# Moving the expert-weight loads to ScalarE's DMA queue, spreading the parameter loads, and reordering the last two chunks of a perceiver kernel

## The chip, the cores and the metric

The kernel runs on one core of one Trainium2 chip. The metric is the device time of one execution in microseconds (us); a kernel's figure is the median of its runs. TensorE (PE) does the matmuls, ScalarE (ACT) the exponentials and some copies, VectorE (DVE) and GpSimd (POOL) the other elementwise work. Two queues issue DMAs: SyncE's (SP) and, at the very start only, ScalarE's.

## The reference, cut to what matters

128 latent rows `x` of width 256 attend to 12,544 context rows, then go through a causal attention without softmax and a top-1 mixture of eight experts:

```python
x = x + xattn(layernorm(x), ctx, ctx, Wq, Wk, Wv, Wo, bo)   # 16 heads of 16, softmax over 12544 keys
x = x + attn(layernorm(x), W1, b1, W2, b2)                  # kqv = x @ W1 + b1; causal, no softmax
x = x + ffn(layernorm(x), wg, w1, w2)                       # top-1 gate, 8 experts: relu(x w1[e]) w2[e]
```

Nearly all of the time goes into the first line; the last two take the end of the kernel.

## The kernel before, in words

The context is cut into 49 chunks of 256 keys (CH, NCH). For each chunk `chunks` (L304) calls one *body* on every engine: nine bodies written out (0 to 8, HEAD), then eight passes of a loop that holds four bodies (chunks 9 to 40), then eight bodies written out (41 to 48, TAIL). A body is a pipeline stage: while PE scores chunk c, it projects the keys of chunk c+2 and the values of chunk c+1. In the text "body c" is PE's work from the scores of chunk c to the scores of the next chunk.

One body on each engine:

- **PE** (`pe_pass`, L656): scores 0 and 1 of chunk c (quarter i is a half of the keys by a half of the heads), part 0 of the projections, scores 2, part 1 of the projections, scores 3, then the weighted sums (`pe_weighted`, L524) 2 and 3 of chunk c-1 and 0 and 1 of chunk c. Scores 0 wait for the chunk's stacked keys (`pe_scores`, L511); part 0 waits for DVE's `k_lo` and `v_ready`, since both share one bank of PSUM with the next product.
- **ACT** (`act_pass`, L751): exponential 0, exponential 1, `ctx_hi` of chunk c+3, exponential 2, `k_hi` of chunk c+2, exponential 3. An exponential (`act_weights`, L709) waits for its scores and for the weighted sum that last read its buffer: quarters 0 and 1 have one buffer each for all chunks, quarters 2 and 3 one for odd and one for even chunks.
- **DVE** (`dve_pass`, L854): `v_st` of chunk c+1, `k_lo` of chunk c+2, then in some bodies one step of `dve_centring` (means taken off the bias rows and off the columns of Wo and W2; six steps, in bodies 3 to 8) and half a split of an expert's megabyte into a high and a low part (`dve_experts`, L876). Centring step 0 waits for all ten parameter loads (`pro("rows")`, L896).
- **SP** (`sp_pass`, L390) issues DMAs, in order: the two copies of `k_hi` and the one of `k_lo` that stack the keys of chunk c+2 (L324), the context of chunk c+5 (L319), then parameter loads: `weight_loads` (L337) in bodies 0 to 2, and the megabyte loads of expert weights into `stage`: `down_load` (L356) in bodies 1, 5, 41 and 45 (`DOWN_AT`, L360) and `expert_load` (L351) in the first body of each pass of the loop. There is one `stage`, so a load needs the split before it to be finished; before, the order of SP's waits sees to that.

The order is written out by hand; nothing plans it. In the last two bodies (47 and 48) there is nothing left to project, and body 47 also does scores 0 and 1 of chunk 48. What follows chunk 48 is the normalisation, the second attention and the experts.

Of the kernel before, what the change touches and what calls it, by code (L numbers as in the profile page):

```python
# [30 lines left out]
P = 128  # L31
T = 128
D = 256
# [5 lines left out]
NCH = S // CH  # L39
KEYT = CH // P  # L40
RING = 4
AHEAD = 2
# [3 lines left out]
Q4 = 4  # L46
# [11 lines left out]
E = 8  # L58
# [46 lines left out]
def perceiver_kernel(nc, x, ctx_t, wq, wk, wv, wo, bo, w1, b1c, b1v, w2, b2, wg, m1, m2, consts, out):  # L105
    with ExitStack() as ctx:
# [230 lines left out]
        def weight_loads(sp, c):  # L337

            if c == 0:
                sp.dma_start(c_sb[:, EARLY:], consts[:, EARLY:]).then_inc(pro("rows"), 16)  # L340
                for dst, src in ((wo_sb[:, :, 0:D], wo), (w1_sb[:, :, :], w1), (w2_sb[:, :, 0:D], w2), (wg_sb[:, :, :], wg)):
                    sp.dma_start(dst, src).then_inc(pro("rows"), 16)
            if c == 1:
                sp.dma_start(b1_rows[::EW, :], b1c.rearrange("p c -> c p"), allow_slow_non_contiguous=True).then_inc(pro("rows"), 16)
                sp.dma_start(b2_t[:, :], b2.rearrange("o (e p) -> (o p) e", p=P), allow_slow_non_contiguous=True)\  # L345
                  .then_inc(pro("rows"), 16)
            if c == 2:
                for dst, src in ((bo_sb, bo), (b1v_sb, b1v), (b2_sb, b2)):
                    sp.dma_start(dst[:, 0:D], src.to_broadcast([P, D])).then_inc(pro("rows"), 16)

        def expert_load(sp, it):  # L351

# [9 lines left out]
        def sp_pass(sp, s, first):  # L362
            c = Chunk(0)
            if first:
                sp.dma_start(wk_f, wk).then_inc(pro("wk"), 16)
            load(sp, s, c, 0)
            if first:
                wq_once = wq.rearrange("p e (j s r) -> p e j s r", j=NPAIR, s=NSLOT)[:, :, :, 0, :]
                for e in range(KT):
                    sp.dma_start(wq_sb[:, e, :, :], wq_once[:, e, :, :]).then_inc(pro("wq"), 16)  # L370
            if first:
                sp.dma_start(wv_f, wv).then_inc(pro("wv"), 16)
            load(sp, s, c, 1)
            if first:
                sp.wait_ge(pro("kst_set"), 1)
                sp.wait_ge(pro("k_first"), 1)
                sp.dma_start(kst_first[0::STEP, :, :], k_first[:, :, :]).then_inc(pro("kst_first"), 16)
            load(sp, s, c, 2)
            if first:
                sp.wait_ge(pro("kst_set"), 4)  # L380
            stack_high(sp, s, c, 0)
            stack_low(sp, s, c, 0)
            load(sp, s, c, 3)
            stack_high(sp, s, c, 1)
            stack_low(sp, s, c, 1)
            load(sp, s, c, 4)
            if first:
                sp.wait_ge(pro("cleared"), CLEARED + 1)

            def body(c):  # L390
                if c.has(AHEAD):
                    stack_high(sp, s, c, AHEAD)
                    stack_low(sp, s, c, AHEAD)
                if c.has(AHEAD + 3):
                    load(sp, s, c, AHEAD + 3)
                if first and c.it is None:
                    weight_loads(sp, c.u)
                elif first and c.u == 1:
                    expert_load(sp, c.it)
                if first and c.it is None and c.u in DOWN_AT:  # L400
                    down_load(sp, DOWN_AT[c.u])
            chunks(sp, body)

        def pool_ctx_lo(pool, s, c, k):
# [220 lines left out]
        def pe_pass(pe, s, first):  # L625
# [30 lines left out]
            def body(c):  # L656
# [4 lines left out]
                if c.has(AHEAD):  # L661
                    pe_projections(pe, s, c, 0)
                    pe_scores(pe, s, c, 2)
                    pe_projections(pe, s, c, 1)
                    pe_scores(pe, s, c, 3)
                elif c.has(1):
                    for t in range(KEYT):
                        pe_values(pe, s, c, 1, t)
                    for i in (2, 3):
                        pe_scores(pe, s, c, i)  # L670
                if c.has(-1):
                    for i in (2, 3):
                        pe_weighted(pe, s, Chunk(c.u - 1, c.it), i)
# [1 line left out]
                    for i in (2, 3):  # L675
                        pe_scores(pe, s, c, i)
                for i in (0, 1):
                    if c.it is None and c.u == NCH - 2:
                        pe_scores(pe, s, Chunk(NCH - 1), i)
                    pe_weighted(pe, s, c, i)  # L680
            chunks(pe, body)
            for i in (2, 3):
# [26 lines left out]
        def act_weights(act, s, c, i):  # L709
            act.wait_ge(s("scores"), Q4 * c.n(0) + (i + 1))  # L710
            back = 1 if i < 2 else 2
            if c.has(-back):
                act.wait_ge(s("weighted"), Q4 * c.n(-back) + (i + 1))
            nc.scalar.activation(weights_of(c, i)[:, :], s_ps[i % 2][:, :], ACT.Exp).then_inc(s("weights"), 1)  # L714

        def act_pass(act, s, first):
# [34 lines left out]
            def body(c):  # L751
                for i in range(Q4):
                    act_weights(act, s, c, i)
                    if i == 1 and c.has(AHEAD + 1):
                        act_ctx_hi(act, s, c, AHEAD + 1)
                    if i == 2 and c.has(AHEAD):
                        act_keys(act, s, c, AHEAD)
# [61 lines left out]
        def dve_pass(dve, s, first):  # L819
# [34 lines left out]
            def body(c):  # L854
                if c.has(1):
                    dve_values(dve, s, c, 1)
                if c.has(AHEAD):
                    dve_keys(dve, s, c, AHEAD)
                if first and c.it is None and 3 <= c.u < HEAD:
                    dve_centring(dve, c.u - 3)  # L860
                if first:
                    dve_experts(dve, c)
            chunks(dve, body)
# [657 lines left out]
```

## Time and profile before

| | |
|---|---|
| median of 3 runs | 329.05 us (328.52 to 329.25) |
| the profiled execution | 330.3 us |
| its span, first to last instruction | 328.4 us |
| PE busy | 313.3 us, 95% of the span |
| ACT busy | 247.8 us, 75% |
| DVE busy | 149.3 us, 45% |
| mean granted TensorE clock | 0.994 of full speed |
| moved by DMA | 52.49 MB |

The profile is one execution, some 1.3 us above the median. Shares over the span say little here: PE is busy nearly always, so what can be won is where it is not, or where it runs at a lower clock. The rows for that come from stretches of a few microseconds, one body long.

### The profile page before, as it was taken

The page shows a single profiled execution, that of the slowest core. Times are in us where ns is not written, and L with a number is a line of the kernel's source. Part 1 is how long each engine was busy: PE and PEld are TensorE (multiplying, and loading weights), DVE is VectorE, ACT ScalarE, POOL GpSimd, SP SyncE. Part 2 cuts the span into 40 slices and gives each one's busy share as a digit, 9 for nine tenths or more (in the row PEclk, how much of TensorE's full clock was granted, in tenths as well). Part 3 has the DMA queues.
Part 4 walks back from the last instruction along what each step waited for, and adds up shares of the span by engine and source line. Part 5 has one row for each costly group of instructions (what it writes and reads, how often), then busy time and mean ns, then how long its engine had stood idle before and what let it go on. Part 6 is the DMA issues. An engine that isn't in the chain of part 4 may idle for free.

```text
span 328.4 us, 16998 instructions
## 1 busy us (share of the span) xinstructions
PE 313.3 (95%) x7412; PEld 264.9 (81%) x7412; DVE 149.3 (45%) x292; ACT 247.8 (75%) x321; POOL 66.6 (20%) x73
## 2 busy tenths in 40 slices
PE   8898889999899999999999999999999999989894
PEld 4687778888798988888888888888888888757462
DVE  7622186572451533634525427244245272634671
ACT  6596687898798989898889898988898988741130
POOL 7421113121121212121212121212121211002000
PEclk9999799999999999999999999999999999999999
DMA  6539745545527346455363373553633733409300
GB/s 184 161 93 288 240 137 192 185 130 189 185 83 262 105 132 236 134 185 178 109 255 112 125 242 125 166 197 118 243 124 117 257 115 96 151 2 365 151 2 23
DMA packets 35706, 52.49 MB, mean 160 GB/s; under 512 B 6740, under 2 KB 26964, under 8 KB 33620
## 3 DMA queue, kind: packets, MB, share of 16 engines
q1 hardware_dynamic: 35380, 51.76, 47.6%
q8 instruction: 28, 0.46, 0.6%
q10 hardware_dynamic: 288, 0.20, 0.2%
q14 instruction: 10, 0.08, 0.1%
HBM read 32.52 MB, written 0.13 MB: 99 GB/s over the span
## 4 chain that ended last, share of the span: by engine, by line
PE 84%; DVE 5%; DMA 3%; SPq 3%; issue 2%; ACT 2%; POOL 1%; DVEq 0%; ACTq 0%; POOLq 0%
PE k_ps L477 34%; PE o_ps L535 25%; PE s_ps L520 13%; DMA b_sb<-in_b 1%; DMA kst<-k_lo 1%; PE v_ps L484 1%; PE o_ps L622 1%; PE v_ps L1438 1%; SPq L324 1%; PE s_ps L1405 1%; ACT weights_f L714 1%; PE k_ps L1426 1%; SPq L345 1%; DVE m_hi L868 1%; PE k_ps L448 0%
## 5 line engine op out<-in xcount | busy, mean ns | idle before, releaser
L714 ACT ACTIVATE weights_f<-s_ps 128x1024 f32<-128x1024 f32 x196 | 196.1, 1028 | 42.0 <-PE s_ps L520 40.8
L772 DVE TENSOR_SCALAR v_st<-v_ps 128x512 f32<-128x512 f32 x49 | 33.9, 691 | 146.2 <-PE v_ps L484 143.2
L407 POOL TENSOR_TENSOR ctx_lo<-ctx_f,ctx_hi 128x512 f16<-128x512 f32 x49 | 57.2, 1166 | 207.9 <-ACT ctx_hi L690 205.9
L535 PE MATMUL o_ps<-weights_f,v_st 128*17 128x128 f32 x3136 | 96.2, 273 | 1.2 <-issue 1.0
L535 PEld LDWEIGHTS o_ps<-weights_f,v_st 128*17 128x17 f32 x3136 | 81.3, 97 | 7.1 <-issue 1.3
L477 PE MATMUL k_ps<-ctx_hi,wk_hi 64*128 64x256 f16 x376 | 72.2, 272 | 1.3 <-DVE k_lo L763 1.0
L520 PE MATMUL s_ps<-q_st,kst 64*128 64x128 f16 x1568 | 69.3, 217 | 3.1 <-DMA kst<-k_lo 3.0
L484 PE MATMUL v_ps<-wv_hi,ctx_hi 64*128 64x256 f16 x376 | 72.3, 272 | 0.0
L484 PE MATMUL v_ps<-wv_lo,ctx_hi 64*128 64x256 f16 x376 | 71.7, 271 | 0.0
L477 PE MATMUL k_ps<-ctx_hi,wk_lo 64*128 64x256 f16 x376 | 71.7, 271 | 0.0
L477 PE MATMUL k_ps<-ctx_lo,wk_hi 64*128 64x256 f16 x376 | 71.6, 271 | 0.0
L484 PE MATMUL v_ps<-wv_hi,ctx_lo 64*128 64x256 f16 x376 | 71.6, 271 | 0.0
L520 PEld LDWEIGHTS s_ps<-q_st,kst 64*128 64x128 f16 x1568 | 52.2, 94 | 17.1 <-issue 8.8
L477 PEld LDWEIGHTS k_ps<-ctx_lo,wk_hi 64*128 64x128 f16 x376 | 35.6, 95 | 4.6
L477 PEld LDWEIGHTS k_ps<-ctx_hi,wk_lo 64*128 64x128 f16 x376 | 35.7, 95 | 4.4
L484 PEld LDWEIGHTS v_ps<-wv_lo,ctx_hi 64*128 64x128 f16 x376 | 35.7, 95 | 0.1
L484 PEld LDWEIGHTS v_ps<-wv_hi,ctx_lo 64*128 64x128 f16 x376 | 35.6, 95 | 0.1
L763 DVE SCALAR_TENSOR_TENSOR k_lo<-k_ps,k_hi 128x512 f16<-128x512 f32 x49 | 33.8, 690 | 1.3
L477 PEld LDWEIGHTS k_ps<-ctx_hi,wk_hi 64*128 64x128 f16 x376 | 30.1, 95 | 4.4 <-issue 1.6
L871 DVE SCALAR_TENSOR_TENSOR m_lo<-stage,m_hi 128x512 f32 (+1 forms) x48 | 31.9, 706 | 2.2
L696 ACT ACTIVATE k_hi<-k_ps 128x512 f16<-128x512 f32 x49 | 29.8, 608 | 3.0 <-PE k_ps L448 1.3
L690 ACT ACTIVATE ctx_hi<-ctx_f 128x512 f16<-128x512 f32 x49 | 30.9, 631 | 0.2 <-DMA ctx_f<-in_ctx_t 0.2
(214 smaller groups left out, 194.6 us busy)
## 6 DMA issues: line engine op xcount, KB each, us to landing
ctx_f<-in_ctx_t SPq DMA_DIRECT2D x49, 256.0 KB, 2.8
kst<-k_hi SPq DMA_DIRECT2D x98, 128.0 KB, 2.1
stage<-in_m SPq DMA_DIRECT2D x12, 1024.0 KB, 5.5
kst<-k_lo SPq DMA_DIRECT2D x49, 128.0 KB, 2.1
m_sb<-in_m SPq DMA_DIRECT2D x4, 1024.0 KB, 7.9
w_sb<-in_w SPq DMA_DIRECT2D x1, 768.0 KB
stage<-in_wk SPq DMA_DIRECT2D x1, 256.0 KB, 2.9
wq_sb<-in_wq SPq DMA_DIRECT2D x2, 128.0 KB, 4.2
```

The costliest lines, as they stand in the source:

```text
L324: eng.dma_start(kst[c.ring(k)][slot::STEP, :, :], src[b][:, :, :]).then_inc(s(f"stack{b}"), 16)
L407: nc.gpsimd.tensor_tensor(ctx_lo[b][:, :, :], ctx_f[c.parity(k)][:, :, :], ctx_hi[b][:, :, :], ALU.subtract).then_inc(s("ctx_lo"), 1)
L477: return nc.tensor.matmul(k_ps3[:, m, :], w[rows, n % KT, m * P:(m + 1) * P], src[bk][rows, n % KT, :], start=(part == 0 and m == 0 and n ...
L484: return nc.tensor.matmul(v_ps3[:, t, :], src[bv][rows, n % KT, t * P:(t + 1) * P], w[rows, n % KT, :], start=(part == 0 and t == 0 and n ...
L520: mm = nc.tensor.matmul(s_ps[half][:, a * 512 + j * T:a * 512 + (j + 1) * T], kst[b][rows, p, key0:key0 + P], q_st[rows, p, :], start=True ...
L535: mm = nc.tensor.matmul(o_ps[half][PR * j:PR * j + VC, col:col + T], v_st[b][:, t, half * HH + h, :], weights_of(c, i)[:, w:w + T], start= ...
L690: nc.scalar.activation(ctx_hi[b][:, :, :], ctx_f[c.parity(k)][:, :, :], ACT.Copy).then_inc(s("ctx_hi"), 1)
L696: nc.scalar.activation(k_hi[c.parity(k)][:, :, :], k_ps3, ACT.Copy, scale=1.0 / GROWN)\
L714: nc.scalar.activation(weights_of(c, i)[:, :], s_ps[i % 2][:, :], ACT.Exp).then_inc(s("weights"), 1)
L763: nc.vector.scalar_tensor_tensor(out=k_lo[b][:, :, :], in0=k_ps3, scalar=1.0 / GROWN, in1=k_hi[b][:, :, :], op0=ALU.mult, op1=ALU.subtract ...
L772: nc.vector.tensor_scalar(v_st[b][:, :, :, 0:HD], v_ps3.rearrange("p t (h d) -> p t h d", h=H), 1.0 / GROWN, None, ALU.mult)\
L871: op = nc.vector.scalar_tensor_tensor(out=lo[:, a, :], in0=stage[:, a, :], scalar=GROWN, in1=hi[:, a, :], op0=ALU.mult, op1=ALU.subtract)
```

## The change

1. `weight_loads`: of the ten parameter loads, `wo` and the constants stay in SP's body 0. `w2`, `wg` and the three bias rows come in body 2, the two loads of single words (`b1_rows`, `b2_t`) in body 3, `w1` (768 KB) in body 4.
2. The twelve megabyte loads go from SP's queue to ACT's. ACT issues them right behind exponential 0 of a body: `down_load` in bodies 2, 6, 42 and 46, `expert_load` in the second body of each pass of the loop. Each now has its own wait for the split before it (for the first, that `k_lo` of chunk 2 is done, which stands for the last reader of what lay in `stage`).
3. `dve_centring`: six steps in bodies 5 (0 and 1), 6 (2 and 3), 7 and 8, in place of one each in bodies 3 to 8.
4. Body 47 on PE: after the scores, weighted 2 of chunk 46, weighted 0 of 47, scores 0 of 48, weighted 3 of 46, scores 1 of 48, weighted 1 of 47. Before: weighted 2 and 3 of 46, scores 0 of 48, weighted 0 of 47, scores 1 of 48, weighted 1 of 47. The counts that exponentials 0 and 3 of chunk 48 wait for follow this order.

```diff
--- before.py
+++ after.py
@@ -338,15 +338,18 @@
 
             if c == 0:
                 sp.dma_start(c_sb[:, EARLY:], consts[:, EARLY:]).then_inc(pro("rows"), 16)
-                for dst, src in ((wo_sb[:, :, 0:D], wo), (w1_sb[:, :, :], w1), (w2_sb[:, :, 0:D], w2), (wg_sb[:, :, :], wg)):
-                    sp.dma_start(dst, src).then_inc(pro("rows"), 16)
-            if c == 1:
+                sp.dma_start(wo_sb[:, :, 0:D], wo).then_inc(pro("rows"), 16)
+            if c == 2:
+                sp.dma_start(w2_sb[:, :, 0:D], w2).then_inc(pro("rows"), 16)
+                sp.dma_start(wg_sb[:, :, :], wg).then_inc(pro("rows"), 16)
+                for dst, src in ((bo_sb, bo), (b1v_sb, b1v), (b2_sb, b2)):
+                    sp.dma_start(dst[:, 0:D], src.to_broadcast([P, D])).then_inc(pro("rows"), 16)
+            if c == 3:
                 sp.dma_start(b1_rows[::EW, :], b1c.rearrange("p c -> c p"), allow_slow_non_contiguous=True).then_inc(pro("rows"), 16)
                 sp.dma_start(b2_t[:, :], b2.rearrange("o (e p) -> (o p) e", p=P), allow_slow_non_contiguous=True)\
                   .then_inc(pro("rows"), 16)
-            if c == 2:
-                for dst, src in ((bo_sb, bo), (b1v_sb, b1v), (b2_sb, b2)):
-                    sp.dma_start(dst[:, 0:D], src.to_broadcast([P, D])).then_inc(pro("rows"), 16)
+            if c == 4:
+                sp.dma_start(w1_sb[:, :, :], w1).then_inc(pro("rows"), 16)
 
         def expert_load(sp, it):
 
@@ -395,10 +398,6 @@
                     load(sp, s, c, AHEAD + 3)
                 if first and c.it is None:
                     weight_loads(sp, c.u)
-                elif first and c.u == 1:
-                    expert_load(sp, c.it)
-                if first and c.it is None and c.u in DOWN_AT:
-                    down_load(sp, DOWN_AT[c.u])
             chunks(sp, body)
 
         def pool_ctx_lo(pool, s, c, k):
@@ -668,6 +667,14 @@
                         pe_values(pe, s, c, 1, t)
                     for i in (2, 3):
                         pe_scores(pe, s, c, i)
+                if c.it is None and c.u == NCH - 2:
+                    pe_weighted(pe, s, Chunk(c.u - 1), 2)
+                    pe_weighted(pe, s, c, 0)
+                    pe_scores(pe, s, Chunk(NCH - 1), 0)
+                    pe_weighted(pe, s, Chunk(c.u - 1), 3)
+                    pe_scores(pe, s, Chunk(NCH - 1), 1)
+                    pe_weighted(pe, s, c, 1)
+                    return
                 if c.has(-1):
                     for i in (2, 3):
                         pe_weighted(pe, s, Chunk(c.u - 1, c.it), i)
@@ -675,8 +682,6 @@
                     for i in (2, 3):
                         pe_scores(pe, s, c, i)
                 for i in (0, 1):
-                    if c.it is None and c.u == NCH - 2:
-                        pe_scores(pe, s, Chunk(NCH - 1), i)
                     pe_weighted(pe, s, c, i)
             chunks(pe, body)
             for i in (2, 3):
@@ -709,7 +714,9 @@
         def act_weights(act, s, c, i):
             act.wait_ge(s("scores"), Q4 * c.n(0) + (i + 1))
             back = 1 if i < 2 else 2
-            if c.has(-back):
+            if c.it is None and c.u == NCH - 1 and i in (0, 3):
+                act.wait_ge(s("weighted"), Q4 * (NCH - 2) + (0, None, None, 1)[i])
+            elif c.has(-back):
                 act.wait_ge(s("weighted"), Q4 * c.n(-back) + (i + 1))
             nc.scalar.activation(weights_of(c, i)[:, :], s_ps[i % 2][:, :], ACT.Exp).then_inc(s("weights"), 1)
 
@@ -751,6 +758,16 @@
             def body(c):
                 for i in range(Q4):
                     act_weights(act, s, c, i)
+                    if first and i == 0 and c.it is None and c.u - 1 in DOWN_AT:
+                        n = DOWN_AT[c.u - 1]
+                        if n == 0:
+                            act.wait_ge(fast("k_lo"), AHEAD + 1)
+                        else:
+                            act.wait_ge(pro("split"), n if n < 2 else E + n)
+                        down_load(act, n)
+                    if first and i == 0 and c.it is not None and c.u == 2:
+                        act.wait_ge(pro("split"), c.it - HEAD // RING + 2)
+                        expert_load(act, c.it)
                     if i == 1 and c.has(AHEAD + 1):
                         act_ctx_hi(act, s, c, AHEAD + 1)
                     if i == 2 and c.has(AHEAD):
@@ -856,8 +873,9 @@
                     dve_values(dve, s, c, 1)
                 if c.has(AHEAD):
                     dve_keys(dve, s, c, AHEAD)
-                if first and c.it is None and 3 <= c.u < HEAD:
-                    dve_centring(dve, c.u - 3)
+                if first and c.it is None:
+                    for n in {5: (0, 1), 6: (2, 3), 7: (4,), 8: (5,)}.get(c.u, ()):
+                        dve_centring(dve, n)
                 if first:
                     dve_experts(dve, c)
             chunks(dve, body)
```

## Rows read from the trace of the kernel before

**Rows 1.** The page: busy us, share of the span and instructions of each engine.
```profile
PE 313.3 (95%) x7412; PEld 264.9 (81%) x7412; DVE 149.3 (45%) x292; ACT 247.8 (75%) x321; POOL 66.6 (20%) x73
```

**Rows 2.** Windows, one body or stall each: length, busy (instructions) per engine, PEclk, DMA share, GB/s.
```profile
25.82:31.39 5.57, 5.57 (x148) 4.89 (x144) 1.39 (x2) 4.77 (x6) 1.16 (x1) 1.00 0.95 294
31.39:34.00 2.61, 0.00 (x1) 0.00 (x0) 0.00 (x0) 0.00 (x0) 0.00 (x0) 1.00 0.62 155
34.00:41.16 7.16, 7.16 (x145) 5.91 (x146) 1.29 (x2) 4.99 (x6) 1.16 (x1) 0.76 0.88 276
41.16:46.66 5.50, 5.50 (x148) 4.89 (x145) 4.09 (x9) 4.77 (x6) 1.21 (x1) 1.00 0.51 150
46.66:53.38 6.72, 5.75 (x152) 5.14 (x149) 6.62 (x15) 5.00 (x6) 1.33 (x1) 1.00 0.34 112
...
80.99:87.86 6.87, 5.89 (x149) 4.98 (x150) 3.17 (x6) 4.77 (x6) 1.16 (x1) 1.00 0.69 232
```

**Rows 3.** PE's waits over the whole span: us in total, times, longest.
```profile
PE s_ps L520 <- DMA kst<-k_lo: 3.0, 2, 2.6
```

**Rows 4.** Timeline of SP's queue, 14 to 62 us: start, us, line, DMA.
```profile
24.80 1.21 SPq L342 DMA_DIRECT2D w_sb<-in_w  x2
...
26.69 2.21 SPq L324 DMA_DIRECT2D kst<-k_hi  x2
...
32.73 1.52 SPq L358 DMA_DIRECT2D stage<-in_m  x1
...
37.91 0.46 SPq L349 DMA_DIRECT2D b_sb<-in_b  x1
```

**Rows 5.** DMA issues from 23 to 34 us: median us from issue to landing stands last.
```profile
stage<-in_m SPq DMA_DIRECT2D x1, 1024.0 KB, 6.8
...
kst<-k_lo SPq DMA_DIRECT2D x1, 128.0 KB, 5.0
```

**Rows 6.** Timeline of DVE, 17 to 50 us; in brackets the idle time before and its releaser.
```profile
42.43 0.43 DVE L897 TENSOR_TENSOR x_bo<-x_sb,bo_sb 128x256 f32<-128x256 f32 x1 [1.94 <-DMA b_sb<-in_b]
```

**Rows 7.** Timeline: ACT's queue at the start, then PE and ACT in the steady loop.
```profile
1.19 0.45 ACTq L720 DMA_DIRECT2D c_sb<-in_consts  x1
...
213.30 1.05 ACT L714 ACTIVATE weights_f<-s_ps 128x1024 f32<-128x1024 f32 x1
214.65 0.62 PE L520 MATMUL s_ps<-q_st,kst 64*128 64x128 f16 x16
215.09 1.94 ACT L714 ACTIVATE weights_f<-s_ps 128x1024 f32<-128x1024 f32 x2 [0.73 <-PE s_ps L520]
```

**Rows 8.** The megabyte loads by line: ns of one issue (min/median/max), first and last start.
```profile
L354 SPq DMA_DIRECT2D stage<-in_m x8: 332/333/338, 78.3 to 232.8; - x8
...
L358 SPq DMA_DIRECT2D stage<-in_m x4: 447/928/1519, 32.7 to 276.7; - x4
```

**Rows 9.** The last two bodies: the chain's piece of DMA, then PE's and ACT's timeline.
```profile
280.58 4.44 DMA kst<-k_lo
...
285.07 0.40 PE L520 MATMUL s_ps<-q_st,kst 64*128 64x128 f16 x8 [0.37 <-DMA kst<-k_lo]
...
286.15 1.02 ACT L714 ACTIVATE weights_f<-s_ps 128x1024 f32<-128x1024 f32 x1 [1.08 <-PE o_ps L535]
```

**Rows 10.** Instruction fetches of queue 8 in the windows 71:72, 75:76 and 83:84.
```profile
q8 instruction: 1, 0.02, 7.5%
...
q8 instruction: 1, 0.02, 5.7%
...
q8 instruction: 1, 0.02, 6.0%
```

**Rows 11.** The same in 27:28 and 254:255, then the chain where body 42 begins.
```profile
q8 instruction: 1, 0.02, 8.3%
...
q8 instruction: 1, 0.02, 7.6%
...
253.26 0.55 PE s_ps L520 x16
```

## The prediction

> **What bounds the kernel now.** I read the page first: PE is busy for 95% of the span [rows 1], so a gain has to come from the few stretches in which PE stands still or is slow. Then the windows, one body each [rows 2]: an undisturbed body takes 5.50 us, with PE busy in all of it. Four windows are longer, and in them the reader is to see all that the change can touch. Ahead of body 3 PE does nothing for 2.61 us. Body 3 itself then takes 7.16 us with PE busy throughout at a granted clock of 0.76, so part of it ran at the lower of the two levels (1.2 in place of 2.4 GHz) after that stall. Body 5 takes 6.72 us, and DVE is busy for 6.62 of them. Body 11, the third body of the loop's first pass, takes 6.87. Last I asked what ended each. The list of PE's waits puts the 2.61 down to the stacked keys [rows 3], and SP's timeline shows why these were late: their copies were issued from 26.69 on, behind w1 and w2 at 24.80, and the megabyte went out at 32.73, ahead of the next stack [rows 4]; the last copy took 5.0 us to land [rows 5]. Body 5 is DVE's lateness: its first centring step waited 1.94 us for the last bias row [rows 6], issued at 37.91 [rows 4], and the split stood behind that.
>
> **The change, part by part.**
>
> *Spreading the loads* (w1, w2, wg, the two loads of single words and the megabyte no longer stand ahead of chunk 3's or chunk 4's stacks on SP). The two w loads and what followed them held SP from 24.80 to 26.69 [rows 4], so the stack of chunk 3 goes out 1.9 us sooner and its last copy at about 26.0 to 26.6 (three issues of 0.6). With the 5.0 us that this copy took under load [rows 5] it lands at 31.0 to 31.6; PE wants it at 31.39 [rows 2]. So the stall of 2.61 goes, and with it the slow clock, which came only behind the stall: 7.16 - 5.50 = 1.66. A cost remains if the copy takes as long as the megabyte that is now in flight beside it, 6.8 us [rows 5]: 26.0 + 6.8 = 32.8, 1.4 late. Bounds 0 and 1.4; I take 0, as the same copy in the same stretch is the nearest row. The stacks of chunks 4 to 6 have a whole body more to land in, and what now goes out in bodies 2 to 4 is what went out between 24 and 34 us before, spread over 15.
>
> *Centring moved to bodies 5 to 8.* It waits for all ten loads, the last of which is now w1. ACT's k_hi, which starts SP's turn, is done just before exponential 3, 4.1 us into a body (213.30, against a start of 214.65 - 5.50 [rows 7]). Four issues later w1 goes out, some 6.5 into body 4, which now begins at 31.39 + 5.50 = 36.9: at 43.4. Its landing is not shown. Between 5.0 and 6.8 us [rows 5] it is there at 48.4 to 50.2, and DVE, free for it some 4.9 into body 5 (47.3), waits 1.1 to 2.9 us. The wait of 1.94 cost PE 6.72 - 5.50 = 1.22 before [rows 2, 6], but with a split behind it in the same body, and body 5 now has none. Bounds 0 and 1.2; I take 0, and the 1.22 are won. If that cover (DVE's idle time until the next v_st, 3.4 us into a body) is too short, PE's next projection is what waits.
>
> *Twelve loads issued by ACT.* Each puts an issue between exponentials 0 and 1. ACT's own two issues took at most 0.45 us [rows 7], SP's between 0.33 and 1.52 [rows 8]. Behind the issue stand exponential 1, ctx_hi, exponential 2, k_hi and exponential 3, and behind these SP's stacks, DVE's k_lo and PE's next scores. Even wholly serial, 0.45 fits: exponential 3 ends at 214.35 and PE needs its bank only for the second half of the scores that begin at 214.65, some 0.3 later, so 0.6 us are free; ACT idles 0.73 before the next exponential [rows 7]. I take 0; the bounds are 0 and 12 x (1.52 - 0.6) = 11.0, of which a rival is made. The waits for splits are over by then: a split ends early in the next chunk's body, a load comes a whole body later. On SP twelve issues go, which stand behind no other work in the loop, where PE is full: 0.
>
> *Instruction fetches.* PE's window of 6.87 has a cause outside the kernel's own waits: its queue-8 fetches came near 71 and 75, 4 to 5 us apart, then only in the window 83:84 [rows 10], while the first loop load, issued at 78.3 [rows 8], was moving. So one due near 79.5 landed some 5.2 us behind that load's issue, and PE lost 6.87 - 5.50 = 1.37. ACT will issue this load 0.4 into body 10, which ends at 80.99 and so begins at 75.5: at 75.9, 2.4 sooner, and the fetch follows at about 81.1, late by 1.6 and not by 4. That loss goes. But two other loads now come just ahead of a fetch: the first at 25.82 + 0.4 = 26.2, with a fetch in 27:28, and that of body 42 at 253.26 + 0.4 = 253.7, with one in 254:255 [rows 11]. With the same 5.2 us each would be over 4 us late and cost what the other did or somewhat more; if the fetch gets in first, nothing. Each has bounds of 0 and 1.8. I take one of the two at 1.37, so the fetches come to 0 together.
>
> *The last two bodies.* ACT stands idle 1.08 us before exponential 0 of chunk 48, which waits for weighted 0 of chunk 47, which stood behind scores 0 of chunk 48, which waited 0.37 for a stack that landed 4.44 us after its issue [rows 9]. The new order puts that weighted sum ahead of the scores, and the megabyte leaves SP's queue. From there on ACT's four exponentials are the end of the chain. The gain is 0 if the stack still lands at 285.02 and the scores are all that counts, 1.08 at most; I take 0.8, because exponential 1 still has to wait for weighted 1 of chunk 47, now one product later.
>
> **The sum:** 2.61 + 1.66 + 1.22 + 0.80 = 6.29 us, fetches 0. The profiled execution of 330.3 would take 324.0; the median of 329.05, 1.25 below it, becomes 322.8. Two medians of this kernel can be told apart from some 0.2% (0.66 us).
>
> **The rivals.**
>
> *The engines, not the queue* (327.0). Between 25.82 and 31.39 the DMA engines are 0.95 busy [rows 2], and the early megabyte puts as many bytes in front of chunk 3's scores as w1 and w2 took away. Then the stack is as late as before, the stall of 2.61 and the 1.66 of slow clock stay, and 1.22 + 0.80 are left: 329.05 - 2.02 = 327.0. Against it: the stack's copies are now issued ahead of the megabyte, and after 31.39 the engines are only 0.62 busy while PE still waits. The Trainium skill, "DMA: Bandwidth & Descriptors", section "Issuing engines are not separate DMA queues", speaks for this rival: loads started by ACT and by SP interleave on the same 16 engines, and a second issuer saves only issue time; by that rule the 2.61 would mostly stay. The 0.62 is where the trace does not bear it out.
>
> *No new fetch is late* (321.4): the 1.37 of body 11 is won and nothing is paid. For it: both fetches are due within a microsecond of the load's issue. *Both are late* (325.0): 322.8 - 1.37 + 2 x 1.8.
>
> *ACT's issue is long* (slower, 333.8). If an issue on ACT takes as long as SP's longest for this load, 1.52 [rows 8], exponential 3 is 0.92 late against the slack of 0.6 taken off, twelve times: 11.0 us, and 329.05 - 6.29 + 11.0 = 333.8. It decides from an issue of 0.6 + 6.29/12 = 1.12 us on. For it: SP's four loads outside the loop have a median of 0.93. Against it: 0.33 in the loop and 0.45 on ACT's own queue.
>
> **How the numbers follow.** Forecast 0.50; no late fetch 0.18; both late 0.12; engines 0.10; long issue 0.05; something unseen, at any time from 325 to 329, 0.05. The range goes from the case without a late fetch and with a full 1.08 at the end (321.1) to both late (325.0), with a little for the spread of the runs: 321.0 to 325.2. It leaves out 0.20: the engines, the long issue, the unseen. Faster by over 0.2%: 0.93; within: 0.02; slower: 0.05.
>
> **What would show each step.** Body 3 at 5.5 us from 31.4 on, with a clock of 1.00 between 30 and 42, and PE's wait for kst under 0.5. DVE's wait for rows in body 5 without a PE window over 5.6 in bodies 5 to 8. ACT's bodies with a load as long as those without, and an ACT issue under 0.6. Body 11 at 5.5, and a body of 6.5 to 7.3 at 3 or 42 or 43 where a fetch was late. Exponential 0 of chunk 48 with less than 0.3 us of idle time before it. The forecast is wrong if PE still waits over 1.5 us for chunk 3's keys, or if loop bodies average over 5.6.

## The result and the profile after

The changed kernel takes 326.03 us (median of 4 runs, 325.11 to 330.65) against 329.1 beside it: a ratio of 0.9901, 95% interval 0.9876 to 0.9926. The direction was as forecast and the size was not: 322.8 had been predicted, and 326.03 is outside the range of 321.0 to 325.2. Executions over 1.5% slower than the fastest of their kernel are left out of the ratios and not of the medians; the 330.65 is one, and of the profiled executions below those of e7 and e15 are. The profiled execution took 326.03 with a span of 324.2, so it can be set against the 330.3 and 328.4 of before: 4.2 us of span gained, where the sum had 6.29.

The page's line of the engines, which answers to [rows 1]:

```profile
PE 310.7 (96%) x7412; PEld 263.5 (81%) x7412; DVE 147.8 (46%) x292; ACT 247.2 (76%) x321; POOL 66.1 (20%) x73
```

PE is busy 2.6 us less for the same instructions, some 1.6 of it from the slow clock that is gone. The other gains have to be idle time. The windows, one body or stall each, answer to [rows 2]:

```profile
25.55:31.14 5.59, 5.58 (x148) 4.90 (x144) 1.39 (x2) 4.77 (x6) 1.16 (x1) 1.00 0.88 300
31.14:32.12 0.98, 0.00 (x0) 0.00 (x0) 0.00 (x0) 0.00 (x0) 0.00 (x0) 1.00 0.94 303
32.12:37.70 5.58, 5.58 (x147) 4.97 (x148) 1.94 (x4) 4.77 (x6) 1.16 (x1) 1.00 0.68 209
...
43.21:48.70 5.49, 5.49 (x146) 4.88 (x148) 2.78 (x5) 4.77 (x6) 1.16 (x1) 1.00 0.70 231
48.70:55.20 6.50, 5.52 (x147) 4.85 (x146) 3.79 (x12) 4.77 (x6) 1.16 (x1) 1.00 0.91 321
...
71.80:78.07 6.27, 5.50 (x145) 4.83 (x145) 1.37 (x2) 4.77 (x6) 1.16 (x1) 1.00 0.85 285
78.07:83.64 5.57, 5.57 (x146) 5.04 (x148) 1.93 (x4) 4.77 (x6) 1.16 (x1) 1.00 0.38 112
```

The stall ahead of chunk 3 is down from 2.61 to 0.98, and body 3 behind it runs at a granted clock of 1.00 (5.58 us, 7.16 before). Body 5 is whole again (5.49, 6.72 before), and so is body 11 (5.57, 6.87 before). But bodies 6 and 10, undisturbed before, now end in stalls of 0.98 and 0.77, with the DMA engines 0.91 and 0.85 busy. What ended each stall: PE's waits (us in total, times, longest), and the DMA pieces of the chain (start, us).

```profile
PE s_ps L519 <- DMA kst<-k_lo: 3.7, 4, 1.0
```
```profile
25.48 6.60 DMA kst<-k_lo
48.85 6.30 DMA kst<-k_lo
71.84 6.11 DMA kst<-k_lo
271.91 5.59 DMA kst<-k_lo
```

[rows 3] had two such waits, 3.0 in all. Now there are four, ahead of chunks 3, 7, 11 and 47, and every one of these chunks has a megabyte issued by ACT some 0.2 to 0.5 us behind the issue of its last copy, or, at chunk 47, ahead of it (ACT's timeline):

```profile
26.00 1.02 ACT L721 ACTIVATE weights_f<-s_ps 128x1024 f32<-128x1024 f32 x1 [0.92 <-PE s_ps L519]
26.00 0.33 ACTq L361 DMA_DIRECT2D stage<-in_m  x1
26.91 1.02 ACT L721 ACTIVATE weights_f<-s_ps 128x1024 f32<-128x1024 f32 x1
...
49.09 0.35 ACTq L361 DMA_DIRECT2D stage<-in_m  x1
...
72.31 0.35 ACTq L357 DMA_DIRECT2D stage<-in_m  x1
...
271.44 0.34 ACTq L361 DMA_DIRECT2D stage<-in_m  x1
```

The same rows price the issue: it starts with exponential 0, lasts 0.33 to 0.35, and the two exponentials end 1.93 us after the first begins; in bodies without a load such a pair takes 1.94 (the row at 32.56). ACT is busy for 4.77 us of every body, with a load or without.

How the engines share the two queues is seen from windows over DMA, which count packets, MB and the share of 16 engines' time per queue (q1 is SP's, q10 ACT's). First chunk 11's megabyte, in 73.25:76.5:

```profile
q10 hardware_dynamic: 119, 0.97, 93.3%
q1 hardware_dynamic: 10, 0.01, 1.0%
```

and then the loop's next pass, in 94.75:96.5 and 96.5:99.25:

```profile
q1 hardware_dynamic: 408, 0.39, 66.9%
...
q10 hardware_dynamic: 115, 0.94, 91.8%
q1 hardware_dynamic: 24, 0.01, 1.4%
```

SP's queue nearly stands still in the first window while the megabyte moves, though its copies were issued earlier. In the second pass it does not matter, since the three copies had been moved (0.39 MB, 408 packets) by the time the load's packets came; there and in all later passes k_lo lands 2.1 to 2.2 us after its issue. In the first pass the issue of k_lo took 1.26 in place of 0.60 and ended at 73.10, the load's at 72.66: the load came first. The Trainium skill, "DMA: Bandwidth & Descriptors", section "Queues, rings and completion order", says that an engine takes turns between queues but finishes a whole packet of several descriptors of one before it goes to the next. If such a packet holds all that an engine has of the load (119 of the profile's packets over 16 engines, some 7 each), the first window agrees; no run here shows where one ends.

DVE waited longer than before for the last parameter load, now w1 ([rows 6] had 1.94), and at the end ACT's idle time before chunk 48 is down from 1.08 [rows 9] to 0.47:

```profile
51.23 0.43 DVE L915 TENSOR_TENSOR x_bo<-x_sb,bo_sb 128x256 f32<-128x256 f32 x1 [3.08 <-DMA w_sb<-in_w]
```
```profile
283.29 3.06 ACT L721 ACTIVATE weights_f<-s_ps 128x1024 f32<-128x1024 f32 x3 [0.47 <-PE o_ps L534]
```

### The profile page after: what moved, and what is told of

Same layout as the page of the kernel before. It is cut to its first block, busy times and chain, and to the rows that moved or that the text cites. A ratio compares the mean times of both kernels' runs of the same rounds, so it can differ in the third digit from the quotient of the medians.

```text
span 324.2 us, 17000 instructions
## 1 busy us (share of the span) xinstructions
PE 310.7 (96%) x7412; PEld 263.5 (81%) x7412; DVE 147.8 (46%) x292; ACT 247.2 (76%) x321; POOL 66.1 (20%) x73
## 4 chain that ended last, share of the span: by engine, by line
PE 80%; DMA 8%; ACT 4%; DVE 3%; issue 2%; SPq 2%; POOL 0%; ACTq 0%; DVEq 0%; POOLq 0%
PE k_ps L476 32%; PE o_ps L534 23%; PE s_ps L519 13%; DMA kst<-k_lo 8%; ACT weights_f L721 2%; SPq L324 2%; PE o_ps L621 1%; PE v_ps L1456 1%; PE v_ps L483 1%; PE s_ps L1423 1%; ACT k_hi L701 1%; PE k_ps L1444 1%; PE k_ps L447 0%; ACT ctx_hi L695 0%; PE v_ps L463 0%
## 5 line engine op out<-in xcount | busy, mean ns | idle before, releaser
L889 DVE SCALAR_TENSOR_TENSOR m_lo<-stage,m_hi 128x512 f32 (+1 forms) x48 | 31.0, 688 | 2.2
```

The lines of the kernel that those rows point to most:

```text
L889: op = nc.vector.scalar_tensor_tensor(out=lo[:, a, :], in0=stage[:, a, :], scalar=GROWN, in1=hi[:, a, :], op0=ALU.mult, op1=ALU.subtract)
```

## The experiments

The theories, by the letters of the expectations. **L**: a copy of the keys that the engines have not moved when the megabyte's packets come waits for the load to pass, though it was issued earlier on another queue. **T**: the queues take turns packet by packet, and the load's 8 KB packets outweigh the copies' of 1 KB. **B**: the bytes in these stretches delay the copies, on whichever queue. **Q**: the gain comes from ACT's own queue, which frees SP's.

Kernels timed together share their runs of before, whose medians lay between 328.1 and 329.7. Ratios are to these, with 95% intervals. kst is PE's waiting for keys in the profiled execution, with the chunks ahead of which it stood; chunk 48 had such a wait of 0.37 in the kernel before, too.

| run | median us | ratio | span | kst |
|---|---|---|---|---|
| e3 spread and centring alone | 325.93 | 0.9921 [0.9882, 0.9960] | 323.5 | none |
| e6 whole change, loads on SP as before | 325.13 | 0.9879 [0.9832, 0.9926] | 324.7 | none |
| e12 the same again | 325.24 | 0.9923 [0.9887, 0.9959] | 323.2 | 0.2 (48) |
| e8 the change again | 327.34 | 0.9946 [0.9905, 0.9988] | 325.7 | 2.2 (7, 11, 47) |
| e11 ACT's queue alone | 332.69 | 1.0140 [1.0084, 1.0197] | 332.2 | 4.4 (3, 11, 47) |
| e10 last bodies alone | 328.84 | 1.0026 [0.9988, 1.0064] | 326.7 | none |
| e2 loads on SP, new bodies | 332.39 | 1.0112 [1.0046, 1.0179] | 333.6 | 4.6 (5) |
| e1 loads behind exponential 1 | 327.03 | 0.9925 [0.9884, 0.9966] | 324.7 | 3.1 (3, 11, 47) |
| e5 loads behind exponential 2 | 325.71 | 0.9883 [0.9831, 0.9935] | 324.4 | 0.5 (48) |
| e7 loop's loads earlier | 327.21 | 0.9891 [0.9842, 0.9941] | 328.5 | 3.5 (3, 47) |
| e4 rows of 2 KB | 327.26 | 0.9964 [0.9927, 1.0001] | 323.8 | 2.7 (11, 47) |
| e9 half loads | 323.94 | 0.9861 [0.9814, 0.9907] | 322.9 | 1.5 (3, 48) |
| e13 w1 early | 331.09 | 1.0087 [1.0046, 1.0128] | 325.4 | 4.8 (7, 11, 47) |
| e14 half loads, w1 early | 326.64 | 0.9929 [0.9893, 0.9965] | 324.8 | 1.8 (7) |
| e15 the same, first half later | 325.85 | 0.9912 [0.9875, 0.9949] | 328.2 | 3.1 (7, 48) |
| e16 loads on SP, w1 early | 325.40 | 0.9886 [0.9847, 0.9926] | 323.6 | 0.4 (3) |
| e17 half loads, first one later | 323.28 | 0.9866 [0.9826, 0.9906] | 321.9 | 1.2 (4) |
| e18 the same, centring later | 322.48 | 0.9852 [0.9808, 0.9897] | 320.9 | none |

Single executions of one kernel differ by 1 to 6 us, so a reading below rests on a wait that comes or goes, and on a ratio only where its interval is clear.

**Which part won (e3, e6, e12, e8, e11, e10).** e3 is before with parts 1 and 3 of the diff; e6 and e12 are the changed kernel with its second part undone (cut to the main lines):

```diff
+                elif first and c.u == 1:
+                    expert_load(sp, c.it)
+                if first and c.it is None and c.u in DOWN_AT:
+                    down_load(sp, DOWN_AT[c.u])
...
-                    if first and i == 0 and c.it is None and c.u - 1 in DOWN_AT:
...
-                        expert_load(act, c.it)
```

> The kernel before with the parameter loads spread and the centring in bodies 5 to 8, and nothing else: the megabyte loads stay on SP in their old places, the last two bodies in their old order. Theory T: this part has the prologue's gain by itself (2.61 of stall, 1.66 of slow clock, 1.22 of body 5), without the new waits, and 1.37 in body 11 stays lost: 323.6 to 325.0. Theory Q: the stall stays at over 1 us, at chunk 3 or 4, 326.5 to 328.5.

> The change without its second part: parameter loads spread, centring moved, last bodies reordered, the twelve loads on SyncE in their old places. Theory L: the megabyte stands behind the stack in one queue, so PE does not wait for keys in the prologue or the loop; the fetch loss of about 1.4 in the loop's first pass stays. Span 322.5 to 323.5, median of runs below the changed kernel's by 0.5 to 1.5. Theory Q (ACT's queue is needed): slower than the changed kernel by 1 or more.

> The changed kernel with the twelve loads back on SP in the old places (spread, centring and last bodies stay), run again beside the half loads. Theory L: no wait for kst over 0.5 us except at the end, span 323 to 325, time equal to the changed kernel's or up to 1.5 us below it, and above the half loads on ACT's queue by 1 to 3 us. Theory Q: 2 us or more above the changed kernel.

> The changed kernel itself, for a time beside the others on the same chip. The waits of its profile (3.7 us for stacked keys, four times 0.8 to 1.0) come back if they belong to the order of issue; if they are chance, their number and length change from profile to profile. Median 325 to 327.

e8 is the same kernel as the changed one, and its waits show what belongs to the order of issue and what to one execution:

```profile
PE s_ps L519 <- DMA kst<-k_lo: 2.2, 3, 1.0
```

The waits ahead of chunks 7, 11 and 47 came back (0.4, 0.8 and 1.0). The one ahead of chunk 3 did not: there the megabyte was issued 0.58 us behind the last copy, in place of 0.52, and the copy landed after 4.0 us in place of 6.6.

With the loads on SP, issued behind the copies, the waits for keys are gone but for 0.2 ahead of chunk 48, and the same bytes move in the same bodies: theory B falls in this form. The loads are also issued 1.3 to 2.7 us behind the last copy, in place of 0.2 to 0.5, so these three runs do not tell order from time. The times are no worse than the changed kernel's, so Q falls for the whole; e3, at 325.93, came out between the ranges of both theories. What SP's queue has instead are waits that the trace puts down to `issue`, with nothing shown that ended them. They are taken here for late instruction fetches, as in [rows 10]; no run tests this by itself. PE's waits in e6, and in e3:

```profile
PE o_ps L538 <- issue: 2.1, 3, 1.0
...
PE k_ps L480 <- DVE k_lo L774: 0.6, 1, 0.6
```
```profile
PE o_ps L538 <- issue: 1.3, 2, 0.7
...
PE k_ps L480 <- DVE k_lo L766: 0.6, 1, 0.6
```

So moving the loads to ACT changed 1.3 to 2.1 us of such waits, and 0.6 of which more below, for 2.2 to 3.7 of late keys. e11 and e10 are the two other parts, each put into the kernel before alone:

> The kernel before with the twelve loads on ACT's queue alone; parameter loads, centring and last bodies as before. Theory L: the stall ahead of chunk 3 stays at 2 to 4 us, since w1 and w2 still stand ahead of the stack on SP and the megabyte now comes at 26 us beside them; waits for kst come at chunks 7, 11 and 47 too, up to 1.0 us each; time from 1 us below before to 2 above, span 327 to 331. Theory Q (ACT's queue frees SP's for the stacks and that is where the gain comes from): no wait for kst over 0.5 us from chunk 4 on, time 3 us or more below before.

> The kernel before with the new order of the last two bodies alone. By the trace of the changed kernel this part won 0.58 us, 0.8 was forecast: the time falls by 0.2 to 1.0 us against before, at the limit of what runs can tell; exponential 0 of chunk 48 stands idle under 0.6 us where it stood 1.08. The rival, that the late stack of chunk 48 sets the end in any order while the megabyte is still on SP's queue: no gain, scores 0 of chunk 48 still wait for kst.

e11 is slower than before, and by more than any theory had: w1 and w2 stand ahead of chunk 3's keys again, now with the megabyte beside them. Its chain:

```profile
27.08 7.77 DMA kst<-k_lo
...
78.28 5.46 DMA kst<-k_lo
...
277.67 5.40 DMA kst<-k_lo
```

L had chunk 7 in this list as well; it is not there. In the changed kernel w1 stands ahead of chunk 7's keys, in e11 nothing does: the load is issued 0.41 us behind the last copy, which lands after 2.9.

e10's gain cannot be told by its runs, but its trace shows the mechanism: exponential 0 of chunk 48 is idle 0.51 us, 1.08 before.

```profile
285.69 3.06 ACT L722 ACTIVATE weights_f<-s_ps 128x1024 f32<-128x1024 f32 x3 [0.51 <-PE o_ps L535]
```

It shows something else too. Its start is that of before, and in this execution the stall of 2.61 for chunk 3's keys and the slow clock did not come; a wait of 1.80 put down to `issue` stood in their place:

```profile
32.40 0.84 PE L535 MATMUL o_ps<-weights_f,v_st 128*17 128x128 f32 x20 [1.80 <-issue]
```

**Place and form of the load (e2, e1, e5, e7, e4).** e2 puts the loads at the end of SP's turn in the bodies in which ACT issues them; e1 and e5 change the exponential behind which ACT issues (`i == 0` to `i == 1` and `i == 2`, twice); e7 puts the loop's loads behind exponential 3 of the body before; e4 splits the load's 8 KB rows into rows of 2 KB.

> The changed kernel with the twelve loads back on SyncE's queue, in the same bodies (2, 6, the second of each loop pass, 42, 46), at the end of SP's turn. Theory T: a copy of a stack is then never in flight beside a megabyte that was issued later, so the waits at chunks 3, 7, 11 and 47 fall below 0.5 each; a later stack queues behind the megabyte, as before. Time 322.5 to 324.5. Theory B: waits and time as in the changed kernel, 326.0. Theory Q (ACT's own queue is what gained, because SP's queue is what was late): a stall of 2 us or more comes back in bodies 3 to 8, time 328 or more.

> The changed kernel with the twelve megabyte loads issued behind exponential 1 in place of exponential 0, some 0.9 us later in the same bodies. Theory T (turns): the last copy of a stack, issued within 0.5 us of the megabyte on the other queue, has to take turns with it and lands 5.6 to 6.6 us after its issue; 0.9 us later the copy has moved. Then PE's waits for stacked keys fall from 3.7 to below 1.0 and the time from 326.0 to 322.5 to 323.5. Theory B (bytes): the engines are simply full in those stretches, whatever the order; the waits stay at 3 to 4 us and the time within 0.7 of 326.0.

> The changed kernel with the twelve loads behind exponential 2. Behind exponential 1 the issue moved by only 0.3 to 0.6 us (ACT's queue runs ahead of the engine); here it should come some 1.7 us later than in the changed kernel, 2 us into the body, when the last copy of the stack has moved. Theory L (line): a copy whose packets come behind the megabyte's waits for the whole of it, whichever queue it is on. Then no PE wait for stacked keys over 0.3 us is left at chunks 3, 7, 11 and 47, and the span falls from 324.2 to 320.5 to 322. The next body's stack now starts while the megabyte ends, but is needed a body later. Theory B (bytes): the waits stay at 3 us or more in total.

> The changed kernel with the eight loads of the loop one exponential earlier, behind exponential 3 of the first body of a pass, about 1.4 us sooner, so ahead of the stack's last copy in every pass and not only in the first. Theory L: every pass now has a k_lo copy that lands 5.5 us or more after its issue, and PE waits 0.5 to 1.5 us in each of eight passes: span 4 to 10 us above the changed kernel's 324.2. Theory B: no change, as bytes and bodies are the same.

> The changed kernel with the same twelve megabytes laid out in memory so that each partition's 8 KB is read as four rows of 2 KB; queue, place and bytes unchanged. If the copies of a stack (1 KB rows) lose because a turn of the megabyte is 8 KB long (theory T), turns of 2 KB let them through: the late landings of 5.6 to 6.6 us fall to 3 to 4, PE's waits for stacked keys from 3.7 to below 1.0, the time to 322.5 to 323.5. Theory B: unchanged, 325.5 to 326.5; slower than that if short rows make the loads themselves longer.

In e2 no chunk of the four waits, but the loads come too late for DVE's splits (9.42 us for one `stage<-in_m` on the chain, and PE then waits 3.9 us for k_lo, in four pieces), and chunk 5's keys, next behind that load on the same queue, land after 7.6 us, 4.6 too late. In these bodies SP's turn comes too late for the loads, as theory Q had it; in the old ones it does not. In e1 the issue moved by 0.06 to 0.7 us (26.06, 49.83 and 72.94, from 26.00, 49.09 and 72.31): the first is out while exponential 0 still runs, 0.7 us ahead of the exponential 1 (26.75) behind which it stands in the program. The waits at 3, 11 and 47 stay. The one at 7 is gone: with the load 0.63 us behind the last copy, in place of 0.24, the copy landed after 3.2 us and not 6.3. In e5 the issue does move (27.99, 74.30), behind the copies, and the waits for keys go but for 0.5 ahead of chunk 48; a wait of 1.84 for DVE's k_lo in body 7 comes in their place. In e7 the load is ahead of all three copies, and the last of them lands 5.0 to 5.1 us after its issue in the later passes, in place of 2.1. Theory L had waits of 0.5 to 1.5 in each pass; none followed, since PE wants the keys just behind that (landed at 104.0, scores at 104.38). Chunk 3, whose load e7 does not touch, waited 2.9. e4 speaks against T for chunks 11 and 47, where its load is issued 0.4 us ahead of the last copy: with 2 KB packets these waits stay, and in 72.75:76 of that run q1 again stands still:

```profile
q10 hardware_dynamic: 482, 0.98, 86.0%
q1 hardware_dynamic: 3, 0.00, 0.3%
```

For chunks 3 and 7 it leaves T open: e4 has no wait there, and chunk 7's last copy, with the load 0.23 us behind it, landed after 3.4 us where the two executions of the changed kernel had 6.3 and 5.9.

**Half loads (e9).** Two transfers of 512 KB, a body apart, each with its own semaphore:

```diff
-            sp.dma_start(stage[:, :, :], m1[e]).then_inc(pro("experts"), 16)
+            sp.dma_start(stage[:, 2 * h:2 * h + 2, :], src[:, 2 * h:2 * h + 2, :]).then_inc(pro(f"experts{h}"), 16)
...
-                        expert_load(act, c.it)
+                        expert_load(act, c.it, 0)
+                    if first and i == 0 and c.it is not None and c.u == 3:
+                        expert_load(act, c.it, 1)
```

> The changed kernel with each megabyte load in two halves of 512 KB: one behind exponential 0 of the old body, one behind exponential 0 of the next, each with its own semaphore. Same bytes, same queue. Theory L (a copy of the keys that comes behind a load on the engines waits for the whole of it): half a load is half the wait; the keys' copies land within 4 us of their issue, PE's waits for kst fall from 2.2 to 3.7 us to under 0.5, span 320.5 to 322.5. Theory B (the bytes in these stretches are what delays the copies): the waits stay at some 3 us in total, span 324 to 326.

The waits at 7, 11 and 47 are gone and the ratio falls to 0.9861, though not clear of the intervals of the runs above; 1.2 stands ahead of chunk 3. And with chunk 7's keys on time, body 7 has a wait that the changed kernel did not show:

```profile
54.04 0.68 DVE L795 TENSOR_SCALAR v_st<-v_ps 128x512 f32<-128x512 f32 x1
54.64 0.68 DVE L786 SCALAR_TENSOR_TENSOR k_lo<-k_ps,k_hi 128x512 f16<-128x512 f32 x1
```
```profile
55.42 0.27 PE L478 MATMUL k_ps<-ctx_hi,wk_hi 64*128 64x256 f16 x1 [0.64 <-DVE k_lo L786]
```

DVE's two rows stand at the same microseconds in the changed kernel's trace. There PE came 0.98 later and did not notice; e3, e4, e6, e7 and e12 have the same wait of 0.64 to 0.65. DVE's lateness is that of w1.

**Why chunk 7 and chunk 3 (e13, e14, e16, e15).** All four swap w1 (to body 2) with w2, wg and the bias rows (to body 4): e13 in the changed kernel, e14 in the half loads, e16 with the loads on SP. e15 is e14 with the first half of the first load behind exponential 2.

> The changed kernel with w1 in SP's body 2 and w2, wg and the three bias rows in body 4, so that w1 no longer stands on SP's queue ahead of chunk 7's keys and is not the last load that DVE waits for. Theory L (chunk 7's keys are late because they come behind the megabyte that ACT issues at 49): PE still waits 0.4 to 1.0 us for them before chunk 7, span 323.5 to 325.5. Rival W (they are late because of w1's 768 KB, issued at 45.4): no wait before chunk 7. DVE's wait in body 5 for the last row falls from 3.1 to under 2.2 us in either case. What it does to chunk 5's keys is open: w1 is now ahead of them.

> The half loads on ACT's queue and w1 in SP's body 2. With DVE on time in body 5, PE's projection of body 7 no longer waits the 0.64 us for k_lo that the half loads alone left: span 321.8 to 322.6, some 0.3 to 1.0 us below the half loads alone. The wait of 1.2 before chunk 3 stays. If w1 now makes chunk 5's keys late, a wait for kst near 43 instead, and no gain.

> The twelve loads on SP in the old places, w1 in body 2: PE's wait of 0.65 us for k_lo in body 7 goes, span 0.3 to 1.0 below that of the same kernel with w1 in body 4 (323.2 and 324.7 in two executions), so 322.3 to 324.3. The late fetches (1.3 us near 80) stay.

> As the run before it, with the first half of the first load alone behind exponential 2 of body 2 in place of exponential 0, 2 us later, so that the copies of chunk 3's keys are issued ahead of it. Theory L: the wait of 1.2 us before chunk 3 falls under 0.4, span 320.5 to 321.8. Rival C (chunk 3's keys are late because of what SP itself issued ahead of them, context, constants and wo): the wait before chunk 3 stays at 0.8 or more.

The swap was meant to bring DVE's last row sooner and did the reverse: its wait is 3.38 in e13 (3.08 in the changed kernel), 4.76 in e14 and 5.02 in e15, since five issues now stand where one stood; in e16 it is 2.88, and the 0.65 in body 7 stays. That part missed in all four. For chunk 7's keys they are clear. Apart from the megabytes SP's order is the same in e13 and e16, and only the queue and place of these differ: chunk 7's keys are 2.8 us late with the load on ACT's queue and not at all without it, and 1.8 late with half of it. PE's wait in e13:

```profile
55.86 0.62 PE L519 MATMUL s_ps<-q_st,kst 64*128 64x128 f16 x16 [2.79 <-DMA kst<-k_lo]
```

With e11 it follows that neither the load nor what SP has ahead of the keys makes them late by itself. The reading that fits both is that SP's own loads hold the copies back until the megabyte arrives, and that they then wait for it.

For chunk 3 the four runs are not clear. e15 pays 2.8 at chunk 7 and has no wait ahead of chunk 3, but e14, with its first half still behind exponential 0, has none either, and e13 has none with the whole megabyte there. So e15 does not show that the 1.2 of the half loads was the load's. The executions with the parameter loads spread, taken together, show how near the race is. With the load's issue on ACT 0.12 to 0.52 us behind that of chunk 3's last copy (e1, e4, e7, e9, e14, the changed kernel) the copy took 5.4 to 8.1 us. With 0.57 and 0.58 (e13, e8) it took 4.2 and 4.0. With the load 1.2 us or more behind, on either queue, it took 3.4 to 4.1 in six runs, and 5.0, 5.3 and 5.5 in e18, e2 and e16. So what SP itself had ahead of these keys delays them too: e16 waits 0.4 with the megabyte 3.3 us behind them on their own queue.

**The first half load later, w1 in its place (e17, e18).** Half loads, w1 in body 4 as in the change, the first half of the first load behind exponential 2; e18 also moves the centring:

```diff
-                    for n in {5: (0, 1), 6: (2, 3), 7: (4,), 8: (5,)}.get(c.u, ()):
+                    for n in {6: (0, 1), 7: (2, 3), 8: (4, 5)}.get(c.u, ()):
```

> The half loads on ACT's queue with w1 back in body 4 and the first half of the first load behind exponential 2 of body 2. Theory L: no wait for kst before chunk 3 (1.2 us with half loads alone) and none before chunk 7; PE's 0.64 us of waiting for k_lo in body 7 stays; span 321.3 to 322.3, time 0.5 to 1.5 us below the half loads alone (323.9 in another call).

> As the run before it, with the six centring steps in bodies 6 to 8, two in each, in place of bodies 5 to 8. DVE then has w1 and the rows at hand when it comes to them: its wait for them is under 0.5 us, the 0.64 us of PE's wait in body 7 go, span 320.7 to 321.7. If two steps and half a split are too much for a body of DVE (worked out as 1.2 + 2.0 + 2.1 = 5.3 us of 5.5), PE waits for k_lo in bodies 8 and 9 instead and nothing is won.

e17 has no wait ahead of chunks 3 and 7 and a new one, 1.22 ahead of chunk 4, whose last copy has the second half 0.41 us behind it. It covers DVE as chunk 7's did before (no 0.64 there). e18, whose place of the loads is the same, has none in its execution, and no wait for k_lo in bodies 7 and 8. Its windows from body 2 on:

```profile
25.41:30.92 5.51, 5.51 (x156) 4.90 (x148) 1.38 (x2) 4.77 (x6) 1.16 (x1) 1.00 0.90 248
30.92:36.40 5.48, 5.48 (x155) 4.87 (x147) 1.56 (x3) 4.75 (x6) 1.16 (x1) 1.00 0.83 267
...
47.40:52.90 5.50, 5.50 (x152) 4.89 (x145) 1.54 (x3) 4.76 (x7) 1.16 (x1) 1.00 0.77 264
52.90:58.40 5.50, 5.50 (x152) 4.89 (x146) 3.80 (x13) 4.76 (x7) 1.16 (x1) 1.00 0.64 219
```

322.48 us (322.35 to 324.5, 6 runs) is the fastest version here, below both kernels; its interval overlaps that of e17 and e9, so what the centring alone brings is not settled by the times.

## Why the prediction was wrong, point by point

Of the span, 6.29 us were forecast and 4.2 came. Term by term, from the windows:

| term | forecast | measured |
|---|---|---|
| stall ahead of chunk 3 | 2.61 | 2.61 - 0.98 = 1.63 |
| slow clock of body 3 | 1.66 | 7.16 - 5.58 = 1.58 |
| body 5, centring | 1.22 | 6.72 - 5.49 = 1.23 |
| fetches | 1.37 - 1.37 = 0 | 6.87 - 5.57 = 1.30, none new |
| last two bodies (first scores of chunk 47 to `o_sb`) | 0.80 | 10.12 - 9.54 = 0.58 |
| keys of chunks 7, 11 and 47 | not in the sum | -0.98 - 0.77 - 0.98 = -2.73 |

The measured terms come to 3.59; the other 0.6 of the 4.2 lies ahead of the first scores (0.26) and behind the last chunk (0.44), less a little in the bodies between, and its cause stays open.

**The step that failed** is the cost put on the load in flight beside the keys: "Bounds 0 and 1.4; I take 0, as the same copy in the same stretch is the nearest row." The copy went out at 25.48, half a microsecond sooner than forecast, and took 6.60, near the 6.8 of the upper bound and not the 5.0 of the row that was chosen. That row came from a stretch in which the megabyte went out behind the copy; the change puts the two issues 0.5 us apart. And the cost was weighed at one place of four. The prediction asked of each of ACT's loads what the issue costs ACT, set 0.45 at most against a slack of 0.6, rightly (0.33 to 0.36 measured), and did not ask which copy stands on the engines when the load arrives. The upper bound of 1.4 at four places would have shown how much hung on it; the price was 0.77 to 0.98 at each. At chunk 3 it is a matter of the execution: nothing in e8, 0.98 here, 2.9 in e7, with the same first load.

**A second step was covered, not right.** The centring was costed at 0 between bounds of 0 and 1.2, and DVE's wait, forecast at 1.1 to 2.9, was 3.08. PE shows no loss in the changed kernel, but only because chunk 7's keys were later still: where they were on time with the centring in body 5 (e3, e4, e6, e7, e9, e12) PE lost 0.64 or 0.65 us in body 7, in e5 1.84. In e1, where chunk 3's keys had made PE 1.7 late, it lost 0.38, ended 0.10 us behind k_lo like the others though the trace puts it down to `issue`. The cover that the prediction named, DVE's idle time until the next v_st, was too short, and what it named as late next, PE's projection, is what waited.

**The fetches** came out better than the sum: the loss of body 11 went, as argued from the load's earlier issue, and neither of the two new coincidences cost PE anything. This partly cancels the misses above, by luck and not by the sum: without the 1.30 the result would have been 1.3 further off.

**The rivals.** The engines-not-queue rival came nearer to the time (327.0) and had half of the mechanism: a load on a second queue does take the engines from the copies of the first. But it went by bytes where the runs show order and time, and it kept the whole stall of chunk 3 and had nothing elsewhere. The Trainium skill, "DMA: Bandwidth & Descriptors", section "Issuing engines are not separate DMA queues", on which it leaned, says that a second issuer saves issue time only. e6 and e12 agree: with the loads on SP's queue in their old places the kernel takes no longer (ratios of 0.9879 and 0.9923, beside 0.9901 and 0.9946). The rival of a long issue is out: 0.33 to 0.36 at all twelve loads. The slow clock went with the long stall, as forecast: behind the 0.98 of the changed kernel the granted clock stays at 1.00. But a long stall does not always bring it: behind 2.7 us in e11 the next window has 0.54, behind 2.79 in e13 the next body has 1.00; e15, with 2.8 at the same chunk, has 0.70 behind it.

**The size of the largest term** was that of one execution: e10 shows the start of before with a wait of 1.80 in place of the 2.61 and the slow clock. Part of the 4.27 that the prediction set on that stretch is what one execution happened to pay.

## What to carry to other kernels

In this kernel a large load on a second queue did not move beside the small copies of the first: where it came close behind or ahead of them, they waited for most of it. So for each place of such a load, list the copies issued just before it, what holds them back, and how long until their reader wants them; then issue the load behind them, or cut it, as half loads did here; half a load still cost chunk 7 1.8 us in e14, where SP had loads of its own ahead of the keys. And when a wait goes to nothing, look at who was late behind it: in the changed kernel, e13 and e17 late keys had covered a late DVE.

## What was not expected of the hardware

While ACT's megabyte moved, SP's queue got 10 of 129 packets in 3.25 us, and 3 of 485 with 2 KB packets: at this place shorter rows did not help the copies. Where SP's queue had more standing ahead, it got more (24.1% of the engines' time beside 64.0% in 49.25:52.75, ahead of chunk 7), so "waits for the load" in theory L is not exact there. A DMA that stands behind an exponential in ACT's program is issued as that exponential starts, or sooner, not as it ends (both at 26.00; in e1 0.7 us ahead).
